# A selective scan shared between VectorE and GpSimd: low parts and every fourth product with B go to GpSimd

### What does this kernel compute?

```python
delta = softplus(einsum('er,brl->bel', dt_proj_w, dt_lo) + dt_proj_b)
A = -exp(A_log)
def step(state, xs):
    d_t, B_t, C_t, u_t = xs
    dA = exp(d_t[..., None] * A)
    state = state * dA + (d_t * u_t)[..., None] * B_t[:, None, :]
    y_t = einsum('ben,bn->be', state, C_t)
    return (state, y_t)
...
y = y + D[None, :, None] * u
y = y * silu(z)
# then: feed-forward with quantised weights, cross-attention (it uses Wo), mixture of experts
```

### What was edited?

GpSimd computes the low parts of delta and delta*u for the second 128 channels, between its products with C (after tiles 10, 12, 13 and 15). For tiles 3, 7, 11 and so on (8 of 32) ScalarE copies the spread delta*u from PSUM to SBUF (`ucopy`), which frees the banks, and GpSimd multiplies it by B, two tiles ahead of its product with C. `hb` gets a third tile. It and `ucopy` lie in the buffer `G`, whose content Wo is therefore loaded after the last product with C instead of at the start.

```diff
--- before.py
+++ after.py
@@ -45,6 +45,15 @@
 SPLIT = [(0, 0), (1, 0), (0, 1), (1, 1), (2, 0), (2, 1)]
 NSUM_LAG = 4
 HC = 4
+HB = 3
+
+
+def by_pool(t):
+    return t % 4 == 3
+
+
+def pool_tiles(t):
+    return sum(by_pool(i) for i in range(t))
 GRP = 4
 RING = 3
 
@@ -216,7 +225,9 @@
         DELTA_BANK = [2, 0]
         UBC_BANK = 4
         dBu = [work[:, i * T:(i + 1) * T] for i in (2, 3)]
-        hb = [work[:, i * T:(i + 1) * T] for i in (4, 5)]
+        Gf = G[:, :, :].rearrange("p h o -> p (h o)")
+        hb = [work[:, i * T:(i + 1) * T] for i in (4, 5)] + [Gf[:, 0:T]]
+        ucopy = Gf[:, T:2 * T]
         hC = [work[:, i * T:(i + 1) * T] for i in (6, 7, 0, 1)]
 
         def both_banks(bank):
@@ -280,7 +291,7 @@
                      "pool_init ctx_split conv_w sel_ready conv_done u_done zstat zpow znb sz_done xproj_done "
                      "ld_dt wdt_mm wdt_evac bc_evac dpre_done dabs drelu dexp done_1p dln ddelta dhi_done dlo_done "
                      "wabs wsum_done iw_done wq_step wq_done nacol_done gate_done "
-                     "dbc_done ubc_done exp_done dbu_done scan_done hc_done nsum_done yevac yg_done yT_done x1_done "
+                     "dbc_done ubc_done exp_done dbu_done ucopied dbu_pool scan_done hc_done nsum_done yevac yg_done yT_done x1_done "
                      "fst fpow fnorm fxl fscale fq fqT_done fqT_evac mm1_done g1_done fact fpow2 fhq fT_done fT_evac mm2_done "
                      "x2_done prs prv_done G_done G_evac wk_split wqh wql "
                      "aln apow axn axT_done axTH axTL piece_done raw_done psq_done pnorm pT_done pT_evac "
@@ -311,11 +322,12 @@
             sp.dma_start(ctxn[:, :, :], d["ctx"].rearrange("b (h p) c -> p (b h) c", p=P)).then_inc(s["ld_ctxn"], 16)
             sp.dma_start(gw[:, :, :], d["gw"]).then_inc(s["ld_ctxn"], 16)
             sp.dma_start(iota8[:, :], d["iota8"]).then_inc(s["ld_ctxn"], 16)
-            sp.dma_start(G[:, :, :].rearrange("p h o -> p (h o)"), d["Wo"]).then_inc(s["ld_wo"], 16)
             sp.wait_ge(s["wq_done"], 5)
             sp.dma_start(Wqr, d["Wq"]).then_inc(s["ld_wq"], 16)
             sp.wait_ge(s["dlo_done"], 12)
             sp.dma_start(Wkr, d["Wk"]).then_inc(s["ld_wk"], 16)
+            sp.wait_ge(s["hc_done"], ST + 1)
+            sp.dma_start(Gf, d["Wo"]).then_inc(s["ld_wo"], 16)
             sp.wait_ge(s["yT_done"], 2 * B)
             sp.dma_start(stage[:, 4096:6144], d["WvT"]).then_inc(s["ld_wv"], 16)
             sp.wait_ge(s["x2_done"], NT)
@@ -406,7 +418,10 @@
                 if j == 0:
                     pe.wait_ge(s["dlo_done"], (4, 8, 10, 12)[g])
                 if t >= 1:
-                    pe.wait_ge(s["dbu_done"], t)
+                    if by_pool(t - 1):
+                        pe.wait_ge(s["ucopied"], pool_tiles(t))
+                    else:
+                        pe.wait_ge(s["dbu_done"], t - pool_tiles(t))
                 for hf in range(2):
                     last = pe.matmul(ps[:, UBC_BANK + hf, :], sel[:, j, :], XU[:, g, 512 * hf:512 * hf + 512],
                                      start=True, stop=True)
@@ -747,6 +762,11 @@
                 act.wait_ge(s["dbc_done"], t + 1)
                 act.activation(past_first(dA[t % 2]), past_first(dA[t % 2]), ACT.Exp,
                                scale=nacol[:, t:t + 1]).then_inc(s["exp_done"], 1)
+                if t + 1 < ST and by_pool(t + 1):
+                    act.wait_ge(s["ubc_done"], t + 2)
+                    if pool_tiles(t + 1) >= 1:
+                        act.wait_ge(s["dbu_pool"], pool_tiles(t + 1))
+                    act.copy(ucopy, both_banks(UBC_BANK)).then_inc(s["ucopied"], 1)
                 if t >= 12 and t < 24:
                     quantise(t - 12)
                 if t == 1:
@@ -988,23 +1008,24 @@
 
             dbu(0)
             for t in range(ST):
-                if t + 1 < ST:
+                if t + 1 < ST and not by_pool(t + 1):
                     dbu(t + 1)
                 if t == JT + NSUM_LAG - 1:
                     y_out(0)
                 dve.wait_ge(s["exp_done"], t + 1)
-                dve.wait_ge(s["dbu_done"], t + 1)
-                if t >= 2:
-                    dve.wait_ge(s["hc_done"], t - 1)
-                dve.tensor_tensor_scan(hb[t % 2], dA[t % 2], dBu[t % 2], 0.0, ALU.mult, ALU.add).then_inc(s["scan_done"], 1)
+                if by_pool(t):
+                    dve.wait_ge(s["dbu_pool"], pool_tiles(t + 1))
+                else:
+                    dve.wait_ge(s["dbu_done"], t + 1 - pool_tiles(t + 1))
+                if t >= HB:
+                    dve.wait_ge(s["hc_done"], t - HB + 1)
+                dve.tensor_tensor_scan(hb[t % HB], dA[t % 2], dBu[t % 2], 0.0, ALU.mult, ALU.add).then_inc(s["scan_done"], 1)
                 if t == 2:
                     soft_1p(2)
                 if t == 6:
                     soft_delta(2)
                 if t == 20:
                     y_gate(0)
-                if t in (10, 12):
-                    soft_lo(4 + (t - 10) // 2)
             dve.wait_ge(s["gate_done"], 1)
 
             def x1(b):
@@ -1296,9 +1317,34 @@
             pool.wait_ge(s["zstat"], 2 * NT + 1)
             pool.tensor_tensor(rstd[:, :], ve[:, :], nhalf[:, 0:NT], ALU.pow).then_inc(s["zpow"], 1)
 
+            def low_delta(part):
+                half = part - 4
+                pool.wait_ge(s["hc_done"], (11, 14)[half])
+                r_ = slice(64 * half, 64 * half + 64)
+                o_ = slice(64 - 64 * half, 128 - 64 * half)
+                pool.wait_ge(s["dhi_done"], 2 * part + 1)
+                pool.tensor_tensor(past_first(XD[o_, 2 + half, :]), past_first(dlt[1][r_, :]),
+                                   past_first(XD[r_, 2 + half, :].bitcast(F32)), ALU.subtract).then_inc(s["dlo_done"], 1)
+                pool.wait_ge(s["dlo_done"], 2 * part + 1)
+
+            def low_du(part):
+                half = part - 4
+                pool.wait_ge(s["hc_done"], (13, 16)[half])
+                r_ = slice(64 * half, 64 * half + 64)
+                o_ = slice(64 - 64 * half, 128 - 64 * half)
+                pool.wait_ge(s["dhi_done"], 2 * part + 2)
+                pool.wait_ge(s["ddelta"], 6)
+                pool.tensor_tensor(XU[o_, 2 + half, :], dab[1][r_, :], XU[r_, 2 + half, :].bitcast(F32),
+                                   ALU.subtract).then_inc(s["dlo_done"], 1)
+                pool.wait_ge(s["dlo_done"], 2 * part + 2)
+
             pool.wait_ge(s["bc_evac"], 2)
             pool.wait_ge(s["dlo_done"], 8)
             for t in range(ST):
+                if t + 2 < ST and by_pool(t + 2):
+                    pool.wait_ge(s["ucopied"], pool_tiles(t + 3))
+                    pool.wait_ge(s["scan_done"], t + 1)
+                    pool.tensor_tensor(dBu[(t + 2) % 2], ucopy, Bs, ALU.mult).then_inc(s["dbu_pool"], 1)
                 pool.wait_ge(s["scan_done"], t + 1)
                 if t >= HC:
                     pool.wait_ge(s["nsum_done"], t - HC + 1)
@@ -1306,11 +1352,15 @@
                     pool.wait_ge(s["sel_ready"], 1)
                     pool.wait_ge(s["ctx_split"], 2)
                 if t < ST - 1:
-                    pool.tensor_tensor(hC[t % HC], hb[t % 2], Cs, ALU.mult).then_inc(s["hc_done"], 1)
+                    pool.tensor_tensor(hC[t % HC], hb[t % HB], Cs, ALU.mult).then_inc(s["hc_done"], 1)
                 else:
                     for hf in range(2):
                         c_ = slice(512 * hf, 512 * hf + 512)
-                        pool.tensor_tensor(hC[t % HC][:, c_], hb[t % 2][:, c_], Cs[:, c_], ALU.mult).then_inc(s["hc_done"], 1)
+                        pool.tensor_tensor(hC[t % HC][:, c_], hb[t % HB][:, c_], Cs[:, c_], ALU.mult).then_inc(s["hc_done"], 1)
+                if t in (10, 13):
+                    low_delta(4 + t // 13)
+                if t in (12, 15):
+                    low_du(4 + t // 15)
             pool.wait_ge(s["sz_done"], NT)
 
             def f_stat(b):
```

### What did one profiled run look like?

One profiled execution on the slowest core, in us unless ns is written; L12 is line 12 of the kernel. 1 busy time (PEld: TensorE's weight loads), 2 busy tenths in 40 slices (PEclk: granted clock), 3 DMA queues, 4 the chain that ended last, 5 costly groups with the idle time before them and its releaser, 6 DMA issues.

```text
span 707.4 us, 9058 instructions
## 1 busy us (share of the span) xinstructions
PE 612.6 (87%) x2893; PEld 456.2 (64%) x2900; DVE 519.8 (73%) x1011; ACT 328.0 (46%) x634; POOL 366.7 (52%) x324
## 2 busy tenths in 40 slices
PE   5967658788475779999999899999999889999996
PEld 4523324333253568877878688788888667787785
DVE  4799999799887668787898779976786475344322
ACT  2943445434061564448635585355544553333331
POOL 1035555566106767777668667677856222222222
PEclk9979989899788899999999999999999999999998
DMA  9300000040100000000000000200000201110001
GB/s 310 141 2 0 0 0 1 0 178 0 60 0 1 0 1 1 0 1 2 0 1 1 1 1 0 92 0 1 1 1 2 62 26 34 56 46 23 1 1 59
DMA packets 8061, 19.65 MB, mean 28 GB/s; under 512 B 1416, under 2 KB 4872, under 8 KB 7248
## 3 DMA queue, kind: packets, MB, share of 16 engines
q1 hardware_dynamic: 7936, 18.73, 7.7%
q0 software_dynamic: 80, 0.36, 0.2%
HBM read 18.04 MB, written 1.05 MB: 27 GB/s over the span
## 4 chain that ended last, share of the span: by engine, by line
PE 49%; DVE 30%; issue 12%; POOL 4%; ACT 3%; DMA 1%; POOLq 0%; DVEq 0%; SPq 0%; ACTq 0%
PE ps L336 16%; DVE work L999 6%; PE ps L651 6%; PE ps L538 6%; PE ps L561 5%; PE ps L570 5%; POOL work L1309 4%; DVE hs L1151 3%; PE ps L528 2%; PE ps L548 2%; DVE rr L1127 2%; PE ps L355 2%; PE ps L637 1%; DVE stage L1145 1%; ACT work L810 1%
## 5 line engine op out<-in xcount | busy, mean ns | idle before, releaser
L1309 POOL TENSOR_TENSOR work<-work,bcz 128x1024 f32<-128x1024 f32 x31 | 78.1, 2520 | 81.9 <-DVE work L999 81.9
L810 ACT ACTIVATE work<-ps,hs,rq 128x256 f32<-128x256 f32 x128 | 71.1, 559 | 101.0 <-DVE hs L1156 98.8
L1375 POOL TENSOR_TENSOR rK<-work,rK 128x512 fp32r<-128x512 f32 (+1 forms) x28 | 36.1, 1288 | 96.2 <-ACT rK L858 96.2
L336 PE MATMUL ps<-rA 128*128 128x512 f32 (+1 forms) x304 | 78.9, 393 | 1.1 <-DVE x L1172 1.1
L1344 POOL TENSOR_TENSOR work<-work 128x512 f32<-128x512 f32 x64 | 66.7, 1042 | 22.7 <-ACT work L803 22.2
L1151 DVE TENSOR_REDUCE hs<-ps 128x2 f32<-128x512 f32 x64 | 44.0, 688 | 40.6 <-PE ps L538 40.1
L397 PE MATMUL ps<-work,nwin 128*128 128x512 f32 x128 | 68.3, 662 | 5.6 <-DVE stage L981 4.1
L999 DVE TENSOR_TENSOR_SCAN work<-ps,work 128x1024 f32<-128x1024 f32 x32 | 72.9, 2280 | 0.0
L1364 POOL TENSOR_TENSOR work<-work,hs 128x512 f32<-128x512 f32 x64 | 66.5, 1040 | 11.8 <-DVE hs L1161 11.8
L748 ACT ACTIVATE ps<-ps,nacol 128x1020 f32<-128x1020 f32 x32 | 34.7, 1084 | 79.6 <-PE ps L422 79.6
L570 PE MATMUL ps<-G,work 128*128 128x256 f32 x256 | 67.1, 385 | 2.0 <-DVE work L1167 1.6
(11 more groups left out here) (216 smaller groups left out, 1311.9 us busy)
## 6 DMA issues: line engine op xcount, KB each, us to landing
bcz<-in_moe SPq DMA_DIRECT2D x14, 384.0 KB, 3.2
stage<-in_w SPq DMA_DIRECT2D x2, 1024.0 KB, 9.6
G<-in_Wo SPq DMA_DIRECT2D x1, 2048.0 KB, 9.5
stage<-in_Wq SPq DMA_DIRECT2D x1, 2048.0 KB, 7.8
x<-in_x SPq DMA_DIRECT2D x1, 1024.0 KB, 7.5
cstage<-in_Wk SPq DMA_DIRECT2D x1, 1024.0 KB, 10.0
stage<-in_WvT SPq DMA_DIRECT2D x1, 1024.0 KB, 4.8
out<-work SPq DMA_DIRECT2D x4, 256.0 KB, 2.2
```

The costliest lines, as they stand in the source:

```text
L336: last = pe.matmul(out, a, r, start=(n == 0), stop=(n == len(terms) - 1))
L810: act.activation(Pb[n % 4][:, qt, :], ps[:, n % 2, qt * S:qt * S + S], ACT.Exp, bias=hs[:, n % 4, 2 + qt:3 + qt], scale=rq[:, (n // GRP) % ...
L1309: pool.tensor_tensor(hC[t % HC], hb[t % 2], Cs, ALU.mult).then_inc(s["hc_done"], 1)
```

### How long did it take before?

| | before |
|---|---|
| time, median of 3 runs | 709.29 us (709.12 to 710.03) |
| profiled execution: time, span | 709.26 us, 707.4 us |
| busy: TensorE, VectorE, ScalarE, GpSimd | 612.6, 519.8, 328.0, 366.7 us |
| 32 scans on VectorE | 72.9 us, 2280 ns each, from 43.0 us to 176.1 us |
| 31 whole products with C on GpSimd | 78.1 us, 2520 ns each |
| 105 to 134 us: VectorE, ScalarE, GpSimd busy | 25.23, 11.36, 16.57 us |
| 134 to 176 us: VectorE, ScalarE, GpSimd busy | 40.72, 20.44, 26.59 us |
| load of Wo into G | 2048 KB, 9.5 us from issue to landing |

### Faster or slower?

Change in run time: -1.6%.

The changed kernel takes 698.53 us in the median (four runs, 695.94 to 699.66) against 709.59 us before (four runs, 709.12 to 710.03): ratio 0.984, interval 0.981 to 0.987, or about 11 us. It is faster, as forecast, and inside the forecast range, but 4.0 us above the point of 694.5 us.

A forecast was written before the change was run, and what follows sets the result against it. VectorE sets the scan stage's pace; relieved of at most 18.2 us, it leaves GpSimd the limit, ending near 164 us instead of 178.8 us. About 15 us less gives 694.5 us, range 690.5 to 700.

The forecast's parts named there:

- VectorE's relief: VectorE, scan stage: four low parts (9.1 us) and eight products (another 9.1 us) leave it; ceiling 18.2 us.
- The forecast's further 3.4 us: VectorE, scan stage: perhaps 3.4 us more if the wait before one product near 134 us goes too.
- GpSimd becomes the limit from tile 10 on: GpSimd, scan stage: 75.5 us of products and low parts from tile 10, ending near 164 instead of 178.8 us.
- VectorE leads again in steady state: Scan stage: four tiles cost GpSimd 12.1 us against 12.8 us on VectorE, so VectorE still leads.
- where GpSimd's work from tile 10 on begins: GpSimd, scan stage: tile 10 begins near 86.8 us instead of 89.1 us, two products earlier.
- The third tile of h lets VectorE run ahead: Scan stage: with the third tile VectorE runs ahead while GpSimd's low parts pass; no size given.
- Wo loaded late costs nothing: After the scan stage: Wo issued near 164 us, takes 9.5 us, first use near 181 us: no cost.
- The end carries over one to one: After the scans: their earlier end shortens the whole kernel equally, about 15 us less.

### Why was the forecast right, and where it was 4 us short?

**The main cause.** The kernel is 11 us faster because 17 us of work left VectorE, the engine that set the pace of the scan stage; it is not 17 us faster because GpSimd, which took that work, became the limit for a third of the stage. With the eight products put back alone (only the low parts moved) the kernel took 700.6 us, with the low parts put back alone (only the products moved) 703.7 us, with both back 710.0 us: the moves are worth 9.4 and 6.3 us singly and 11.5 us together. And when two of the eight products were given back to VectorE, which then had 2.3 us more to do, the kernel became faster, 695.0 against 698.5 us.

**VectorE's relief, forecast as 18.2 us: right.** Its busy time fell by 17.2 us. The second low part of each pair had been dear (3.4 us, the first 1.2 us) because a product of GpSimd was under way when it began. Two other operations became longer, 1.57 and 2.21 us where they had been 1.20 us, since GpSimd was now at work when they began; that is 1.4 us. The forecast's further 3.4 us, if a wait of VectorE near 134 us were to go, did not come: with the eight products put back that wait was still 3.13 us long, and in the changed kernel 1.30 us of it were left, with others in its place.

**GpSimd becomes the limit from tile 10 on: right up to about tile 20.** It worked without a gap from 87.7 to 130.5 us; after that it waited for scans again. The forecast was 75.5 us of work from tile 10 on and 1.5 us of waits; measured were 170.1 - 92.4 = 77.7 us, of which 3.6 us were waits and 74.1 us work. The total came out close because the two errors, 1.4 us too much work and 2.1 us too little waiting, nearly cancel. The Trainium skill, page "GPSIMD Engine Reference", section "3.1 Elementwise — side-by-side cycle accounting", has 4497 ns for a sum of two inputs of 2048 fp32 values per partition; halved, an estimate, that would be 2.25 us for 1024. The trace has 2.35 to 2.38 us for each such product, and 4.70 us for two in a row, so it agrees within 6%.

**VectorE leads again in steady state, 12.8 us for four tiles: right.** GpSimd's products with B after catching up start at 135.20, 147.95 and 160.71 us, about 12.75 us apart, each after a gap of 1.1 to 1.25 us.

**The step that failed: where GpSimd's work from tile 10 on begins.** The forecast let GpSimd's product with C of tile 10 start when scan 10 ends, at 86.8 us. It started at 92.4 us, 5.6 us later.

- 3.4 us are GpSimd's own queue. The product with B for tile 11 is placed ahead of the product with C of tile 9, so both stood before that of tile 10 when its scan ended at 89.0 us. The product placed ahead took 2.3 us; the forecast had left it out. The other 1.1 us are ScalarE: scan 9 had ended near 86.7 us, but the copy of tile 11, behind two high parts and an exponential, was there only at 87.7 us.
- 1.9 us are the first scan's later start (44.9 against 43.0 us). It can't be put down to the change: in the eight kernels profiled here the first scan starts between 43.0 and 44.9 us, and with only the product of tile 15 put back on VectorE at 43.05 us. What sets it stays open.
- The rest, 0.3 us, comes from VectorE, which won 1.9 us up to the end of scan 10 where 2.3 us were forecast (the times are rounded). Three products had left it by then, not two, but the 1.4 us of the two longer operations and a wait of 0.70 us for TensorE went against that.

In all the stage ended at 170.1 us instead of 164 us, 6.1 us late. The forecast missed by 4.0 us only, because what follows the stage took 2.4 us less than before. The forecast had nothing for that, so this part is luck.

**The end of the stage.** The product with B of tile 31 stands ahead of the products with C of tiles 29 to 31, so the stage ends 4.7 us after the last scan ends, where it had been 2.7 us; with the eight products put back it was 2.7 us again. This costs 2.0 us. VectorE's waits from first to last scan grew from 3.4 to 8.4 us, of which 6.0 us go back to GpSimd. The 2.0 us at the end and the 5.0 us of added waits, 7.0 us together, are within 0.3 us the 6.7 us of freed VectorE time that the stage did not gain.

**The third tile of h lets VectorE run ahead: right.** With two tiles the kernel took 704.9 us, and the scans waited 13.4 us for products with C. Without the moved work it brings nothing (710.0 us against 709.5 us before).

**Wo loaded late costs nothing: right.** Its first use, now at 187.9 us, shows no wait for a DMA, and the kernel with the late load and no moved work took as long as the one before.

**The end carries over one to one: nearly.** From the end of the stage to the end of the span 528.6 us became 526.2 us. Part of it can be read in the last 52 us, in windows of before and after (us, then busy us and count of TensorE, its weight loads, VectorE, ScalarE and GpSimd, granted clock of TensorE, share and rate of the DMA engines):

```profile
655.00:707.40 52.40, 46.46 (x255) 38.43 (x253) 16.83 (x25) 14.68 (x23) 13.98 (x11) 0.94 0.06 21
```

```profile
645.00:696.30 51.30, 45.62 (x255) 37.69 (x253) 16.83 (x25) 14.67 (x23) 14.02 (x11) 0.97 0.06 21
```

The same matmuls (255) ran at a granted clock of 0.97 instead of 0.94 (1.00 is the higher of the two levels, 2.4 GHz, and a value below it a mean over the window) and took 0.8 us less. Whether this belongs to the change or to the run was not settled: the four runs of the changed kernel have spans from 694.2 us (mean clock 0.963) to 697.9 us (0.950), as wide as the miss of the forecast.

### What carries over to other kernels?

Moving work from the engine that sets the pace pays until the receiving engine has no gap left, and that has to be counted stretch by stretch: here GpSimd had no room for both the low parts and all the products around tiles 10 to 16, and giving two of eight products back made the kernel 3.5 us faster. GpSimd worked through its queue in order, so an operation placed ahead for a later tile delayed every result behind it, waited there for its own operand, and was paid once more at the end of the loop, with 2.0 us. Two moves that are worth 9.4 and 6.3 us alone are not worth 15.7 us together when they go to the same engine.

### What was not expected of the hardware?

When VectorE has an operation with two inputs in SBUF beside a GpSimd product, one of them or both take longer. The timeline of the changed kernel around 73 us, first VectorE, then GpSimd:

```profile
70.84 2.21 DVE L943 TENSOR_TENSOR stage<-stage,cstage 128x1024 f32<-128x1024 f32 x1
73.08 3.25 DVE L945 TENSOR_TENSOR cstage<-stage,u 128x1024 f32<-128x1024 f32 x1
```

```profile
69.61 2.36 POOL L1347 TENSOR_TENSOR work<-G,bcz 128x1024 f32<-128x1024 f32 x1 [2.54 <-ACT G L769]
71.93 3.32 POOL L1355 TENSOR_TENSOR work<-G,bcz 128x1024 f32<-128x1024 f32 x1
75.21 3.33 POOL L1355 TENSOR_TENSOR work<-work,bcz 128x1024 f32<-128x1024 f32 x1
79.74 2.35 POOL L1355 TENSOR_TENSOR work<-work,bcz 128x1024 f32<-128x1024 f32 x1 [1.19 <-DVE work L1022]
```

Undisturbed, the product on GpSimd takes 2.35 us and the operation on VectorE 1.20 us (the time of this first one in the kernel before). The ends of these five look like turns. GpSimd's first product ends at 71.97 us, VectorE's first operation 1.08 us later, GpSimd's next product 2.20 us after that, then VectorE's 1.08 us and GpSimd's 2.21 us later. So the recorded length of each holds, besides its own work, the time until the other engine was done. Scans and products that read one input from PSUM kept their 2.28 and 1.23 us beside GpSimd.

The Trainium skill, page "SBUF — State Buffer", section "Who interferes with whom", says that a VectorE instruction with two SBUF inputs contends with a GpSimd instruction that reads SBUF, and that one with at most one SBUF input, outside the 2-port modes, does not; the rows agree on both. So the eight products with B, which read PSUM on VectorE, had been free of it, and the low parts had not. In the changed kernel GpSimd is busy when more of VectorE's remaining SBUF operations begin: two of them took 1.0 and 0.4 us longer than before, and the others as long as before.
